# Scan layers of a ViT tower: a hardware loop over groups of sequences, and the same groups written out

## The chip, the cores and the metric

The kernel runs on one core of a Trainium2 chip. The time is device microseconds (us) of one execution. Before the change it is 4204.49 us, the median of three runs (4197.13 to 4205.1).

## The reference, cut to what matters

The tower embeds patches of 128 images, runs two layers of a linear recurrence over the 145 tokens of each, then attention and routed experts. The change lies in the recurrence:

```python
for i in range(2):                       # layers
    A = -jnp.exp(A_log[i])
    Bm = h_in @ W_B[i] + b_B[i]
    Cm = h_in @ W_C[i] + b_C[i]
    dt = jax.nn.softplus(h_in @ W_dt[i] + b_dt[i])
    a = jnp.exp(dt[..., None] * A)
    u = (dt * h_in)[..., None] * Bm[:, :, None, :]
    _, h = jax.lax.associative_scan(_combine, (a, u), axis=1)   # h[t] = a[t] h[t-1] + u[t]
    y = jnp.einsum('bln,bldn->bld', Cm, h) + D_skip[i] * h_in
    y = jax.nn.gelu(y, approximate=False) @ W_mix[i] + b_mix[i]
    h_in = h_in + layernorm(y) * ln_g[i] + ln_b[i]
return h_in @ W_dec + b_dec
```

## The kernel before

The 128 sequences are taken in 43 groups of three (435 columns), and each group passes both layers, so there are 86 steps. A step has 128 x 16 states for its columns, done in 8 pairs of 128 states: TensorE spreads dt and dt*x over the states, ScalarE makes the decay a by an exp, VectorE multiplies by B and scans, GpSimd multiplies by C, and TensorE sums over the states. Buffers are rings of two (PSUM) and four (SBUF), handed on by counting semaphores. The step's preparation (norm, dt, B, C) and its end (gelu, mix, norm, decode) run on the other engines, spread between the pairs of the neighbouring steps. A round is two such steps. Rounds 3 to 41, that is 39 rounds of 16 pairs, are the body of a hardware loop on every engine, in which each wait is for a value worked out from the loop's counter in a register; the rounds before and after it are written out, with waits for constants. SyncE's loads and stores of the groups are in a loop of their own.

Of the kernel before, what the change touches and what calls it, by code (L numbers as in the profile page):

```python
# [24 lines left out]
def at_least(eng, sem, value):  # L25

    if isinstance(value, int) and value <= 0:
        return
    eng.wait_ge(sem, value)  # L29
# [233 lines left out]
def ssm_layers(nc, prm, ident, proj_dram, h1_dram, ngroup=NGROUP):  # L263

    with ExitStack() as ctx:
# [60 lines left out]
        with nc.Block() as block:  # L326
# [18 lines left out]
            @block.sync  # L345
            def _(sp):
                for dst, src in loads:
                    sp.dma_start(dst, src).then_inc(loaded, 16)
# [314 lines left out]
        BEFORE_LOOP = MM_PRE[0] + MM_POST[0] + MM_PRE[0] + MM_PRE[1] + MM_POST[0] + MM_PRE[0]  # L663
        PER_ROUND = sum(MM_POST) + sum(MM_PRE)

        def rounds(eng, run):

            n = ngroup
            run(None, None, (0, 0, 0), 0)
            run((0, 0, 0), None, None, MM_PRE[0])  # L670
            run(None, (0, 0, 0), (0, 1, 1), MM_PRE[0])
            run((0, 1, 1), None, (1, 2, 0), 2 * MM_PRE[0] + MM_POST[0])
            run((1, 2, 0), (0, 1, 1), (0, 3, 2), 2 * MM_PRE[0] + MM_POST[0] + MM_PRE[1])

            def round_of(i, taken, ahead):
                run((0, 2 * i - 1, i), (1, 2 * i - 2, i - 2), (1, 2 * i, i - 1), taken)
                run((1, 2 * i, i - 1), (0, 2 * i - 1, i), (0, 2 * i + 1, i + 1) if ahead else None,
                    taken + MM_POST[1] + MM_PRE[1])

            round_of(2, BEFORE_LOOP, True)  # L680
            with eng.Fori(3, n - 1) as i:
                round_of(i, (i - 2) * PER_ROUND + BEFORE_LOOP, True)
            taken = BEFORE_LOOP + (n - 3) * PER_ROUND
            round_of(n - 1, taken, False)
            taken += PER_ROUND - MM_PRE[0]
            run(None, (1, 2 * n - 2, n - 2), (1, 2 * n - 1, n - 1), taken)
            run((1, 2 * n - 1, n - 1), None, None, taken + MM_POST[1] + MM_PRE[1])
            run(None, (1, 2 * n - 1, n - 1), None, taken + MM_POST[1] + MM_PRE[1])
# [22 lines left out]
        @block.sync  # L711
        def _(sp):
            start = lambda g: min(G * g, B - G) if isinstance(g, int) else G * g

            def patches_from(g, k):
                return proj_dram[:, :, bass.ds(start(g) + k, 1), :].rearrange("d w o h -> d w (o h)")

            def load(g):
                at_least(sp, h0c_mm, g)
                for k in range(G):  # L720
                    sp.dma_start(patches_of(h0, k), patches_from(g, k)).then_inc(h0_in, 16)

            def again(g):
                at_least(sp, dec_mm, g)
                for k in range(G):
                    sp.dma_start(patches_of(h0_again, k), patches_from(g, k)).then_inc(again_in, 16)

            def store(g):
                sp.wait_ge(out_made, g + 1)
                sp.dma_start(h1_dram[:, bass.ds(start(g), G), :], outb[:, :, :]).then_inc(out_stored, 16)  # L730

            load(0)
            again(0)
            for g in range(1, 4):
                load(g)
            with sp.Fori(0, ngroup - 5) as g:
                store(g)
                again(g + 1)
                load(g + 4)
            for g in range(ngroup - 5, ngroup):  # L740
                store(g)
                if g + 1 < ngroup:
                    again(g + 1)
                if g + 4 < ngroup:
                    load(g + 4)
            sp.wait_ge(out_stored, 16 * ngroup)

        @block.tensor
        def _(pe):
            def run(pairs, post, pre, taken):  # L750
# [4 lines left out]
                for j in range(PAIRS):  # L755
# [27 lines left out]
                    if here("dec", j, post):  # L783
                        post1_pe_dec(pe, post[1], post[2], at["dec"])

            rounds(pe, run)

        @block.scalar
        def _(act):
# [27 lines left out]

            act.preload_act_table_set(EXP_LN_SET)
            rounds(act, run)

        @block.vector
        def _(dve):
            def run(pairs, post, pre, taken):
                at = taken_in(post, pre, taken)
                for j in range(PAIRS):
                    if pairs is not None:
                        scan_pair(dve, pairs[0], pairs[1], j)
                if pre is not None:
                    dve.wait_ge(mm_free, at["b"] + 1)

            rounds(dve, run)
# [1169 lines left out]
```

## Time and profile before

| what | us |
|---|---|
| time, median of 3 | 4204.49 |
| the profiled execution's own time | 4206.55 |
| its span | 4204.8 |
| PE busy | 3551.2 |
| VectorE busy | 2912.7 |
| ScalarE busy | 2537.2 |
| GpSimd busy | 2189.8 |

The span in 40 equal slices of 105.1 us (busy tenths; PEclk is the granted TensorE clock in tenths of full speed). The scan layers are the block of nines on DVE, from the fourth slice into the 25th:

```profile
PE   7995888888888888888888874899999999986998
DVE  4443999999999999999999984344544444434555
PEclk9996999999999999999999995898989989978999
```

The costliest two groups of VectorE, one instruction of each for a pair (busy us, mean ns of one, then the idle time of the engine just before them and what ended most of it):

```profile
L501 DVE TENSOR_TENSOR_SCAN h_ring<-a,dx_ps 128x870 f32<-128x870 f32 x688 | 1353.0, 1967 | 130.7 <-DVE dx_ps L494 120.7
L494 DVE TENSOR_TENSOR dx_ps<-dx_ps,b_st 128x870 f32<-128x870 f32 x688 | 720.3, 1047 | 79.0 <-PE dx_ps L445 79.0
```

### The profile page before, as it was taken

Reading aid. Unit: us, or ns where it says so; the run is one execution under the profiler, and the core shown is the slowest. Engines: PE = TensorE matmul, PEld = TensorE weight load, DVE = VectorE, ACT = ScalarE, POOL = GpSimd, SP = SyncE. Lnnn points to the kernel's source line nnn. Section 1 sums busy time; section 2 is a strip of 40 time slices with the busy share of each in tenths; the row PEclk is TensorE's granted clock in tenths of the full one; section 3 lists DMA queues with packets and bytes.
Section 4 is the critical chain, followed back from the end, with each engine's and each line's share of the span. In section 5 each row is a group of like instructions: output and inputs, shape, how many; then the busy total and the mean of one; then the engine's idle time right before and its main releaser. Section 6 shows DMA issues by size and latency. Waiting matters only on the chain. (4 is left out here: it accounts for less than half of the span.)

```text
span 4204.8 us, 91587 instructions
## 1 busy us (share of the span) xinstructions
PE 3551.2 (84%) x29335; PEld 1812.5 (43%) x29336; DVE 2912.7 (69%) x3982; ACT 2537.2 (60%) x4742; POOL 2189.8 (52%) x1574
## 2 busy tenths in 40 slices
PE   7995888888888888888888874899999999986998
PEld 4661222222222222222222221566666666665787
DVE  4443999999999999999999984344544444434555
ACT  2343777777777777777777762455545555533444
POOL 0002777777777777777777771133323333333444
PEclk9996999999999999999999995898989989978999
DMA  6531011111111111111111102011111111102222
GB/s 264 227 130 21 9 13 15 16 14 13 13 13 13 13 13 13 13 17 15 13 13 13 13 9 74 20 36 37 36 36 37 37 36 37 34 30 73 79 79 68
DMA packets 479950, 173.24 MB, mean 41 GB/s; under 512 B 403118, under 2 KB 464849, under 8 KB 475504
## 3 DMA queue, kind: packets, MB, share of 16 engines
q1 hardware_dynamic: 458976, 127.30, 14.1%
q0 software_dynamic: 14128, 38.06, 2.5%
q10 hardware_dynamic: 6624, 4.75, 0.4%
q8 instruction: 159, 2.61, 0.3%
q14 instruction: 63, 0.52, 0.0%
HBM read 120.32 MB, written 52.16 MB: 41 GB/s over the span
## 5 line engine op out<-in xcount | busy, mean ns | idle before, releaser
L509 POOL TENSOR_TENSOR hc<-h_ring,c_st 128x870 f32<-128x870 f32 x688 | 1288.8, 1876 | 513.4 <-DVE h_ring L501 446.3
L501 DVE TENSOR_TENSOR_SCAN h_ring<-a,dx_ps 128x870 f32<-128x870 f32 x688 | 1353.0, 1967 | 130.7 <-DVE dx_ps L494 120.7
L445 PE MATMUL dx_ps<-dtx,spread 32*128 32x435 f32 x2752 | 693.8, 581 | 346.4 <-DVE h_ring L501 346.0
L486 ACT ACTIVATE a<-dt_ps,a_neg 128x432 f32<-128x432 f32 x1376 | 778.2, 618 | 260.7 <-PE dt_ps L445 253.1
L494 DVE TENSOR_TENSOR dx_ps<-dx_ps,b_st 128x870 f32<-128x870 f32 x688 | 720.3, 1047 | 79.0 <-PE dx_ps L445 79.0
L445 PE MATMUL dt_ps<-dt,spread 32*128 32x435 f32 x2752 | 746.9, 582 | 0.7 <-POOL dt L569 0.4
L1281 DVE TENSOR_REDUCE mx<-s_ps 128x4 f32<-128x580 f32 x320 | 243.7, 762 | 556.5 <-PE s_ps L1250 555.6
L445 PEld LDWEIGHTS dx_ps<-dtx,spread 32*128 32x128 f32 x2752 | 208.4, 184 | 826.4 <-DVE h_ring L501 731.8
L1356 POOL TENSOR_TENSOR oT<-o_sb,rec 128x290 f32<-128x290 f32 x128 | 99.8, 802 | 513.9 <-ACT rec L1348 513.9
L476 PE MATMUL y_ps<-hc,gather 128*32 128x435 f32 x2752 | 328.6, 549 | 16.6 <-POOL hc L509 16.6
L1250 PE MATMUL s_ps<-k_sb,q_sb 32*128 32x145 f32 (+1 forms) x4096 | 267.2, 314 | 41.7 <-ACT p_tail L1309 22.5
L1883 ACT ACTIVATE hidT<-h_ps,b_col 128x128 f32<-128x128 f32 x608 | 173.4, 368 | 199.8 <-PE h_ps L1874 199.8
L1846 POOL DMA_INDIRECT out_dram<-res_c,target x152 | 164.0, 1079 | 239.4 <-DVE res_c L1904 234.5
L1250 PE MATMUL s_ps<-q_sb,k_sb 32*32 32x145 f32 (+1 forms) x4096 | 271.0, 322 | 11.6 <-issue 9.7
L445 PEld LDWEIGHTS dt_ps<-dt,spread 32*128 32x128 f32 x2752 | 247.3, 185 | 33.4 <-ACT a L486 29.0
L1250 PEld LDWEIGHTS s_ps<-k_sb,q_sb 32*128 32x128 f32 (+1 forms) x4096 | 189.4, 154 | 144.9 <-issue 125.7
L139 PE MATMUL acc<-pix,w_t 128*128 128x512 f32 (+1 forms) x528 | 223.9, 514 | 0.0
L1250 PEld LDWEIGHTS s_ps<-q_sb,k_sb 32*32 32x32 f32 (+1 forms) x4096 | 190.6, 158 | 47.5 <-issue 43.7
L1874 PE MATMUL h_ps<-tT_c,w_of 128*128 128x128 f32 x1216 | 177.3, 289 | 35.0 <-DVE tT_c L1857 32.3
L1527 POOL DMA_INDIRECT rows<-rows_b,where_int x160 | 159.4, 996 | 72.6 <-issue 43.3
L1309 ACT ACTIVATE p_main<-s_ps 128x580 f32<-128x580 f32 x256 | 166.2, 650 | 39.7 <-PE s_ps L1250 36.5
L227 ACT ACTIVATE pix<-tp 128x512 f32<-128x512 f32 (+1 forms) x132 | 68.9, 522 | 185.4 <-PE tp L153 185.2
(292 smaller groups left out, 5930.8 us busy)
## 6 DMA issues: line engine op xcount, KB each, us to landing
slab<-in_x_dram SPq DMA_DIRECT2D x11, 4992.0 KB, 18.1
rows_c<-rows SPq DMA_DIRECT2D x152, 129.0 KB, 2.0
h<-outb SPq DMA_DIRECT2D x43, 217.5 KB, 2.0
hT<-h SPq DMA_DIRECT2D x32, 290.0 KB, 3.1
h<-proj SPq DMA_DIRECT2D x129, 71.5 KB, 3.6
h_again<-proj SPq DMA_DIRECT2D x129, 71.5 KB, 3.6
proj<-res POOLq DMA_DIRECT2D x11, 832.0 KB, 11.4
hW<-h SPq DMA_DIRECT2D x32, 256.0 KB, 3.2
```

Source lines behind the costliest of these rows:

```text
L139: ins = pe.matmul(acc[:, blk % 2, 0:nph * P], w_t[:, k, :], pix[blk % 2][:, k, 0:nph * P], start=(k == 0), stop=(k == KC - 1))
L445: return pe.matmul(out, spread[32 * r:32 * (r + 1), q, :, :].rearrange("d e n -> d (e n)"), src[32 * r:32 * (r + 1), :], start=True, stop= ...
L476: ins = pe.matmul(y_ps[32 * r:32 * (r + 1), 0:T], gather[:, q, :], hc[i % RING][:, k, :], start=False, stop=(j == PAIRS - 2), skip_group_c ...
L486: nc.scalar.activation(a[r][:, k, :, 1:L], dt_ps[:, k, 0:T].rearrange("d (g l) -> d g l", g=G)[:, :, 1:L], ACT.Exp, scale=a_neg[:, l, 4 * ...
L494: nc.vector.tensor_tensor(u.rearrange("p (k t) -> p k t", k=2), dx_ps[j % 2][:, :].rearrange("p (k t) -> p k t", k=2)[:, :, 0:T], b_st[l][ ...
L501: nc.vector.tensor_tensor_scan(h[r][:, :, :].rearrange("p k t -> p (k t)"), a[r][:, :, :, :].rearrange("p k g l -> p (k g l)"), u, 0.0, AL ...
L509: nc.gpsimd.tensor_tensor(hc[r][:, :, :], h[r][:, :, :], c_st[l][:, :].rearrange("p (o t) -> p o t", o=1).broadcast_to([P, 2, T]), ALU.mul ...
L1250: ins = pe.matmul(out, left[ring][rows32, k, i, (P if u == Q else 0):(LP if u == Q else P)], right[ring][rows32, k, i, 0:L], start=True, s ...
L1281: nc.vector.tensor_reduce(mx[ring % 2][:, QUERIES[n], :].rearrange("p (g k c) -> p g k c", k=SETS, c=HD)[:, 2 * s:2 * s + 2, :, 0], s_ps[: ...
L1309: nc.scalar.activation(dst[:, 2 * s:2 * s + 2, :], s_ps[:, 2 * s:2 * s + 2, 0:HALF], ACT.Exp).then_inc(e_made, 1)
L1874: ins = pe.matmul(h_ps[r % 2][:, c * P:(c + 1) * P], w1_of[r % 2][:, c * P:(c + 1) * P], tT[r % 2][:, :], start=True, stop=True)
L1883: ins = nc.scalar.activation(hidT[r % 2][:, c * P:(c + 1) * P], h_ps[r % 2][:, c * P:(c + 1) * P], ACT.Gelu_apprx_tanh, bias=b1_col[:, bas ...
```

## The change

The hardware loop over rounds 3 to 41 becomes a Python loop, so the rounds are written out on TensorE, VectorE, ScalarE and GpSimd; the loop of SyncE over the groups is written out too. The work, its order on each engine, the tiles and the values waited for are the same; the values are now constants of the instructions.

```diff
@@ rounds(eng, run) @@
-            round_of(2, BEFORE_LOOP, True)
-            with eng.Fori(3, n - 1) as i:
-                round_of(i, (i - 2) * PER_ROUND + BEFORE_LOOP, True)
+            for i in range(2, n - 1):
+                round_of(i, BEFORE_LOOP + (i - 2) * PER_ROUND, True)
             taken = BEFORE_LOOP + (n - 3) * PER_ROUND
             round_of(n - 1, taken, False)
@@ block.sync @@
-            with sp.Fori(0, ngroup - 5) as g:
-                store(g)
-                again(g + 1)
-                load(g + 4)
-            for g in range(ngroup - 5, ngroup):
+            for g in range(ngroup):
                 store(g)
                 if g + 1 < ngroup:
                     again(g + 1)
```

## Rows read from the trace of the kernel before

**Rows 1.** VectorE's timeline: start us, us, instruction, idle before; loop's edges and beyond.

```profile
507.48 1.97 DVE L501 TENSOR_TENSOR_SCAN h_ring<-a,dx_ps 128x870 f32<-128x870 f32 x1
...
2463.93 1.97 DVE L501 TENSOR_TENSOR_SCAN h_ring<-a,dx_ps 128x870 f32<-128x870 f32 x1 [0.20 <-DVE dx_ps L494]
...
2511.33 1.97 DVE L501 TENSOR_TENSOR_SCAN h_ring<-a,dx_ps 128x870 f32<-128x870 f32 x1
```

**Rows 2.** VectorE's waits, 509 to 2470 us: total us, times, longest us.

```profile
DVE h_ring L501 <- DVE dx_ps L494: 120.7, 585, 0.2
DVE h_ring L501 <- ACT a L486: 7.7, 39, 0.2
```

**Rows 3.** Busy time by engine in two stretches, one before the loop, one inside.

```profile
core 0: us, PE busy (x) PEld busy (x) DVE busy (x) ACT busy (x) POOL busy (x), PEclk, DMA share, GB/s
462.00:509.00 47.00, 42.89 (x226) 14.20 (x224) 46.42 (x32) 37.90 (x65) 37.95 (x25) 1.00 0.15 15
...
1000.00:1600.00 600.00, 491.98 (x2706) 163.03 (x2702) 560.68 (x383) 461.06 (x780) 461.31 (x288) 1.00 0.13 13
```

## The prediction

> VectorE bounds the scan layers: it is busy 560.68 of 600 us inside the loop, more than any other engine, and 46.42 of 47 us where the rounds are written out [rows 3]. What it lacks in the loop is its own. Each of the 624 scans there (39 rounds of 16 pairs) starts about 0.2 us after the multiply ahead of it, 128.4 us in all; 39 of them are put down to ScalarE, with the same gap [rows 2]. In the rounds already written out that gap is gone although the same dependence is waited for, so I take it for the cost of a wait whose value comes from a register, on the engine that sets the pace.
>
> [...]
## The result, and the profile after

| | before | after |
|---|---|---|
| time, median of 4, us | 4201.81 (4197.13 to 4205.1) | 4111.09 (4100.67 to 4113.74) |
| the profiled span, us | 4204.8 | 4112.1 |
| instructions in the profile | 91587 | 86063 |

The ratio after to before is 0.9758, 95% interval 0.9735 to 0.9782: 2.4% faster, 90.7 us by the medians.

The slice strips of the changed kernel, as the three of before were shown:

```profile
PE   7995899999999998999999984999999999976998
DVE  4442999999999999999999973344444444434555
PEclk9995999999999999999999975899999999968999
```

TensorE is denser, since the same matmuls are done in less time, and VectorE's last scan of these layers starts at 2473.11 us, where it started at 2562.66. The two costliest groups of VectorE (busy us, mean ns of one, then the idle time before them and its main releaser):

```profile
L501 DVE TENSOR_TENSOR_SCAN h_ring<-a,dx_ps 128x870 f32<-128x870 f32 x688 | 1352.7, 1966 | 23.5
L494 DVE TENSOR_TENSOR dx_ps<-dx_ps,b_st 128x870 f32<-128x870 f32 x688 | 720.4, 1047 | 91.1 <-PE dx_ps L445 89.6
```

The instructions took what they took before (1352.7 us after 1353.0, 720.4 after 720.3). The idle time before the scans fell from 130.7 to 23.5 us. That before the multiplies rose from 79.0 to 91.1 us, for VectorE now waited for TensorE at some places.

VectorE's timeline of the changed kernel at the ends of the same 624 pairs as in [rows 1], and at two places between (start us, us, instruction, idle before):

```profile
512.92 1.97 DVE L501 TENSOR_TENSOR_SCAN h_ring<-a,dx_ps 128x870 f32<-128x870 f32 x1
...
1193.82 1.97 DVE L501 TENSOR_TENSOR_SCAN h_ring<-a,dx_ps 128x870 f32<-128x870 f32 x1
1199.03 1.07 DVE L494 TENSOR_TENSOR dx_ps<-dx_ps,b_st 128x870 f32<-128x870 f32 x1 [3.24 <-PE dx_ps L445]
1200.13 1.97 DVE L501 TENSOR_TENSOR_SCAN h_ring<-a,dx_ps 128x870 f32<-128x870 f32 x1
...
1500.29 1.97 DVE L501 TENSOR_TENSOR_SCAN h_ring<-a,dx_ps 128x870 f32<-128x870 f32 x1
1502.17 1.04 DVE L494 TENSOR_TENSOR dx_ps<-dx_ps,b_st 128x870 f32<-128x870 f32 x1
1503.25 1.97 DVE L501 TENSOR_TENSOR_SCAN h_ring<-a,dx_ps 128x870 f32<-128x870 f32 x1
...
2374.31 1.97 DVE L501 TENSOR_TENSOR_SCAN h_ring<-a,dx_ps 128x870 f32<-128x870 f32 x1
```

The 624 pairs run from 512.92 to 2374.31 us: 1861.39 us, where [rows 1] gave 1956.45. So 95.06 us came off there. From one scan to the next it is now 2.96 us (1500.29 to 1503.25), with no gap ahead of the scan. But at 1193.82 the next scan came 6.31 us later, and VectorE waited 3.24 us for TensorE.

All starts of scans were read out of the timeline. Of the 687 distances 641 are 2.96 or 2.97 us, and five belong to the first steps and the last one, as before. 37 are 3.10 to 3.12 us, about 0.15 us too long. One is 3.40. Three are 6.3 us (after 476.99, 1193.82 and 1862.82 us). These 41 all stand at the same pair of a round, one in each of the 41 rounds from 2 to 42; the three of 6.3 us are in rounds 2, 17 and 31. In the kernel before, the one round of these that was written out, round 2, has the late scan too: 3.10 us, where its neighbours are 2.96. The 624 pairs have 36 of the short ones, the one of 3.40 and two of 6.3: 36 x 0.15 + 0.44 + 2 x 3.34 = 12.5 us over 624 times the undisturbed 2.963 us, which is 1848.9, and together the 1861.4 that was measured.

The rest of the span hardly matters: it started the first scan 2.0 us later, lost 3.4 us ahead of the 624 pairs (3.3 of them the fall at 476.99), and took 3.2 us less after the last scan. 95.06 - 2.0 - 3.4 - 0.1 + 3.2 is the difference of the spans, 92.7 us.

The waits of VectorE in the changed kernel, 509 to 2470 us (us in total, times, longest), answer to [rows 2]:

```profile
DVE dx_ps L494 <- PE dx_ps L445: 34.2, 4, 27.4
```

Both rows of [rows 2], 128.4 us, are gone. What is left is the 27.4 us that also stood ahead of the last step before, and 6.8 us of waits for TensorE. Busy time by engine in three stretches of the changed kernel, in the columns of [rows 3]; the first two are those of [rows 3], and a shorter one follows:

```profile
462.00:509.00 47.00, 42.88 (x210) 13.93 (x208) 43.26 (x31) 35.94 (x62) 34.77 (x22) 0.93 0.15 15
1000.00:1600.00 600.00, 548.27 (x2840) 182.69 (x2836) 589.07 (x402) 481.17 (x815) 481.30 (x300) 0.99 0.15 15
...
470.00:472.00 2.00, 1.26 (x13) 0.46 (x10) 1.97 (x3) 1.97 (x3) 1.85 (x2) 1.00 0.01 4
472.00:474.00 2.00, 1.76 (x7) 0.66 (x8) 2.00 (x2) 1.99 (x3) 1.92 (x3) 1.00 0.00 0
474.00:476.00 2.00, 2.00 (x7) 0.54 (x4) 1.97 (x2) 1.88 (x4) 2.00 (x2) 0.61 0.00 0
476.00:478.00 2.00, 2.00 (x7) 0.63 (x10) 1.97 (x2) 0.62 (x1) 1.95 (x2) 0.50 0.00 0
478.00:480.00 2.00, 2.00 (x9) 0.50 (x2) 0.96 (x1) 0.00 (x0) 0.46 (x1) 0.50 0.00 0
480.00:482.00 2.00, 2.00 (x10) 0.41 (x8) 0.00 (x0) 0.62 (x1) 1.41 (x1) 0.68 0.00 0
```

TensorE was short of work at 470 to 472 us (1.26 of 2 us busy); from 474 us its granted clock fell to 0.50 of full clock for some 7 us (0.61, 0.50, 0.50 and 0.68 in four stretches of 2 us, which is 6.8 us at half clock). It was then busy all the time, and VectorE ran dry at 480 to 482 us (0.00). The other two distances of 6.3 us have the same falls: the trace's clock is at 0.50 for 6.83 us each from 474.5, 1191.3 and 1860.3 us. Inside the loop of before every stretch of 4 us from 508 to 2464 us had a granted clock of 1.00. TensorE was not idle ahead of the fall in round 2, but 3.02 of 4 us busy.

### The profile page after: what moved, and what is told of

It reads as the page before. It is cut to its first block and busy times, and to the rows that moved or that the text cites. A ratio compares the mean times of both kernels' runs of the same rounds, so it can differ in the third digit from the quotient of the medians.

```text
span 4112.1 us, 86063 instructions
## 1 busy us (share of the span) xinstructions
PE 3651.3 (89%) x29335; PEld 1849.4 (45%) x29336; DVE 2916.8 (71%) x3982; ACT 2536.7 (62%) x4742; POOL 2182.2 (53%) x1574
## 3 DMA queue, kind: packets, MB, share of 16 engines
q8 instruction: 227, 3.72, 0.4%
## 5 line engine op out<-in xcount | busy, mean ns | idle before, releaser
L501 DVE TENSOR_TENSOR_SCAN h_ring<-a,dx_ps 128x870 f32<-128x870 f32 x688 | 1352.7, 1966 | 23.5
L486 ACT ACTIVATE a<-dt_ps,a_neg 128x432 f32<-128x432 f32 x1376 | 778.9, 618 | 160.2 <-PE dt_ps L445 148.3
L445 PE MATMUL dt_ps<-dt,spread 32*128 32x435 f32 x2752 | 834.0, 585 | 0.7 <-POOL dt L569 0.4
L494 DVE TENSOR_TENSOR dx_ps<-dx_ps,b_st 128x870 f32<-128x870 f32 x688 | 720.4, 1047 | 91.1 <-PE dx_ps L445 89.6
L445 PEld LDWEIGHTS dt_ps<-dt,spread 32*128 32x128 f32 x2752 | 292.5, 186 | 101.9 <-ACT a L486 97.6
```

Of the source, the lines that this page charges most:

```text
L445: return pe.matmul(out, spread[32 * r:32 * (r + 1), q, :, :].rearrange("d e n -> d (e n)"), src[32 * r:32 * (r + 1), :], start=True, stop= ...
L486: nc.scalar.activation(a[r][:, k, :, 1:L], dt_ps[:, k, 0:T].rearrange("d (g l) -> d g l", g=G)[:, :, 1:L], ACT.Exp, scale=a_neg[:, l, 4 * ...
L494: nc.vector.tensor_tensor(u.rearrange("p (k t) -> p k t", k=2), dx_ps[j % 2][:, :].rearrange("p (k t) -> p k t", k=2)[:, :, 0:T], b_st[l][ ...
L501: nc.vector.tensor_tensor_scan(h[r][:, :, :].rearrange("p k t -> p (k t)"), a[r][:, :, :, :].rearrange("p k g l -> p (k g l)"), u, 0.0, AL ...
```

## What the traces show: where a wait sits

The packed traces hold more than the diff, for they give, with each instruction, the semaphore that it waits for. (They give it as a number; it is named here by what adds to it: dx_spread by TensorE's dx product, u_made by the multiply, a_made by the exp, scanned by the scan, hc_made by GpSimd's product.) In all eight traces each of the 688 multiplies and each of the 688 scans waits for one semaphore. What else the kernel waits for ahead of them is on separate instructions, on none of which the profile counts VectorE as busy. One pair inside the loop of before (start us, us, instruction):

```
1500.16  1.05  TENSOR_TENSOR (multiply)   waits for dx_spread   adds to u_made
1501.24  0.05  FUSED_REGOPS               waits for u_made
1501.34  0.02  EVENT_SEMAPHORE            waits for hc_made
1501.40  1.97  TENSOR_TENSOR_SCAN         waits for a_made      adds to scanned
```

In 390 of the 624 pairs of the loop it is so. In the other 234, three of eight, an ALU_OP of 0.04 us stands in the place of the EVENT_SEMAPHORE and waits for a_made, and the scan waits for hc_made. The scan starts 0.20 us after the multiply's end in the first kind and 0.22 us in the second. One pair of the changed kernel:

```
1500.40  0.05  EVENT_SEMAPHORE            waits for hc_made and a_made
1502.17  1.05  TENSOR_TENSOR (multiply)   waits for dx_spread   adds to u_made
1503.25  1.97  TENSOR_TENSOR_SCAN         waits for u_made      adds to scanned
```

All 688 scans of the changed kernel wait for u_made, and so do the 64 of before that were written out already; they start 0.03 us after the multiply's end. Where u_made's wait went in the loop is also seen in the view of its line in before (count, ns at least, in the median and at most, first and last start us):

```profile
L499 DVEq FUSED_REGOPS  x624: 46/46/53, 510.4 to 2463.8; - x156
```

L499 is the line of the wait for a_made, the one after u_made's. u_made is the scan's wait for the multiply just ahead of it on the same engine, the one that comes last. Written out, the scan itself waits for it; in the loop an instruction ahead of the scan does, which by its name works on registers and by its line on the value of the next wait. So the diff changed two things at once: where the values come from, and where the last wait sits.

**Theory A:** the gap is the price of the place of that wait. **Rival B:** it is the price of a wait for a register's value. **Rival C:** the loop itself, or the registers of the other engines, slow the stage. C is half dead by the traces: the gap, 0.20 or 0.22 us, is there before each of the 624 scans, not at the loop's branch.

## The experiments

The first four ran on one chip, with the kernel before at 4214.92 us (4196.18 to 4228.55) there.

### The loop kept, the wait put on the scan (loop_wait_on_scan)

```diff
@@ scan_pair of the kernel before @@
-            dve.wait_ge(u_made, c + 1)
             dve.wait_ge(a_made, 2 * c + 2)
             at_least(dve, hc_made, c - RING + 1)
+            dve.sem_inc(tick, 1)
+            dve.wait_ge(u_made, c + 1)
```

Nobody waits for the new semaphore `tick`. In the trace of this run all 688 scans wait for u_made, as they do in the changed kernel, and the other two waits are on `tick`'s increment and ahead of it; one pair in the loop (start us, us, instruction):

```
1503.22  0.05  FUSED_REGOPS
1503.32  0.05  EVENT_SEMAPHORE            waits for a_made and hc_made   adds to tick
1504.36  1.05  TENSOR_TENSOR (multiply)   waits for dx_spread            adds to u_made
1505.44  1.97  TENSOR_TENSOR_SCAN         waits for u_made               adds to scanned
```

In three pairs of eight an ALU_OP ahead of the EVENT_SEMAPHORE waits for a_made.

> The loop of before is kept on every engine, with values from registers. Only VectorE's order of waits before the scan is changed: the waits for ScalarE and GpSimd come first, on a small semaphore instruction, and the wait for VectorE's own multiply rides on the scan itself; in before it sits on a register instruction ahead of the scan. Theory A (the 0.2 us is the price of where the wait sits): the scans in the loop come every 2.96 to 2.98 us in place of 3.135, and the kernel takes 4095 to 4120 us. Rival B (it is the price of a wait for a register's value, wherever it sits): 3.135 us stays, and 4195 to 4215 us. Rival C (the loop itself or the other engines' register waits): also about 4200 us.

Measured: 4098.51 us, ratio 0.9733 (0.9681 to 0.9784). VectorE's timeline of this run, inside the loop (start us, us, instruction; no idle time is noted, as the scan starts 0.03 us after the multiply's end):

```profile
1501.39 1.05 DVE L495 TENSOR_TENSOR dx_ps<-dx_ps,b_st 128x870 f32<-128x870 f32 x1
1502.48 1.97 DVE L503 TENSOR_TENSOR_SCAN h_ring<-a,dx_ps 128x870 f32<-128x870 f32 x1
1504.36 1.04 DVE L495 TENSOR_TENSOR dx_ps<-dx_ps,b_st 128x870 f32<-128x870 f32 x1
1505.44 1.97 DVE L503 TENSOR_TENSOR_SCAN h_ring<-a,dx_ps 128x870 f32<-128x870 f32 x1
```

2.96 us from scan to scan, in a loop, with every value from a register, and in three pairs of eight with one instruction more than in the loop of before. Theory A holds; B and C fall.

Two more things stand in this trace. Inside the loop ScalarE's waits are those of before, and no scan there is more than 0.03 us late apart from one of 3.06 us in the loop's first round. In round 2, which is written out, there is one fall of the clock, with 6.31 us to the next scan.

### Written out, the wait put ahead (written_wait_ahead)

```diff
@@ scan_pair of the changed kernel @@
-            dve.wait_ge(u_made, c + 1)
-            dve.wait_ge(a_made, 2 * c + 2)
             at_least(dve, hc_made, c - RING + 1)
+            dve.wait_ge(a_made, 2 * c + 2)
+            dve.wait_ge(u_made, c + 1)
```

In the trace of this run 684 of the 688 scans then wait for hc_made (the first four for a_made), and the wait instruction ahead of them, at the line of u_made's wait, has u_made and a_made. One pair, and the view of that line (L500):

```
1501.90  1.05  TENSOR_TENSOR (multiply)   waits for dx_spread            adds to u_made
1502.98  0.05  EVENT_SEMAPHORE            waits for u_made and a_made
1503.08  1.97  TENSOR_TENSOR_SCAN         waits for hc_made              adds to scanned
```

```profile
L500 DVEq EVENT_SEMAPHORE  x688: 21/50/50, 364.2 to 2522.8; - x172
```

> The changed kernel, all written out with constants, but on VectorE the wait for its own multiply is moved off the scan, onto a wait instruction ahead of it, and the scan carries the wait for GpSimd. Theory A (place of the wait): the gap of about 0.2 us comes back for all 688 pairs, the scans come every 3.11 to 3.14 us, and the kernel takes 4205 to 4235 us, as slow as the loop or slower though no wait is for a register. Rival B (register values): nothing changes, 4100 to 4115 us.

Measured: 4163.83 us, ratio 0.9891 (0.9856 to 0.9925). VectorE's timeline of this run:

```profile
1500.02 1.97 DVE L501 TENSOR_TENSOR_SCAN h_ring<-a,dx_ps 128x870 f32<-128x870 f32 x1
1501.90 1.05 DVE L494 TENSOR_TENSOR dx_ps<-dx_ps,b_st 128x870 f32<-128x870 f32 x1
1503.08 1.97 DVE L501 TENSOR_TENSOR_SCAN h_ring<-a,dx_ps 128x870 f32<-128x870 f32 x1
1504.96 1.04 DVE L494 TENSOR_TENSOR dx_ps<-dx_ps,b_st 128x870 f32<-128x870 f32 x1
1506.14 1.97 DVE L501 TENSOR_TENSOR_SCAN h_ring<-a,dx_ps 128x870 f32<-128x870 f32 x1
```

The scans come every 3.06 us, 0.10 us later than with the wait on the scan, and no register is involved. The scan starts 0.13 us after the multiply's end, where it was 0.03. B's time (4100 to 4115) is out. But A's size was too large: 0.10 us of the loop's 0.173 came back, not all. The rest, 0.07 us, is seen only in the loop, where the misplaced wait is on a register instruction (FUSED_REGOPS, 0.05 us) with one more instruction between it and the scan. In three pairs of eight that one is a second register instruction (ALU_OP, 0.04 us), and their periods are 3.147 us in the mean; in the other five it is a wait instruction (EVENT_SEMAPHORE, 0.02 us), and they are 3.129. So register instructions may cost something behind a wait that is met last. That is the author's estimate from these periods; no run isolates it. VectorE leaves slack here, and the late scans and the falls of rounds 2, 17 and 31 are not in this trace, with ScalarE as in the changed kernel.

### VectorE alone written out (only_vector_written)

```diff
@@ rounds, of the kernel before, with written=True for VectorE alone @@
+            if written:
+                for i in range(3, n - 1):
+                    round_of(i, (i - 2) * PER_ROUND + BEFORE_LOOP, True)
+            else:
             with eng.Fori(3, n - 1) as i:
```

> Only VectorE's rounds 3 to 41 are written out; TensorE, ScalarE, GpSimd and SyncE keep the loop. If VectorE's own gap is the whole gain: 4095 to 4120 us. If the other engines' register waits take part of it: between 4125 and 4200 us. The written-out kernel lost about 10 us to three stretches at half TensorE clock; if they come from VectorE's faster pace and TensorE's pause ahead of the mix product, they can come here too.

Measured: 4088.26 us, ratio 0.97 (0.9657 to 0.9744), with the scans 2.96 us apart. One of its four executions took 6141.44 us, which nothing here explains, and which the ratio leaves out. VectorE alone brings all of the gain, and more than was expected. Its 624 pairs took 1849.55 us (511.27 to 2360.82), 11.8 us less than in the changed kernel, without a fall of the clock between rounds 3 and 41 or a scan more than 0.03 us late, apart from one of 3.06 us at 526.09. In round 2, which is written out on every engine, there is one fall, as in the changed kernel. So the other engines, written out, cost something.

### All but VectorE written out (all_but_vector_written)

The same edit, with written=True for TensorE, ScalarE and GpSimd, and not for VectorE.

> TensorE, ScalarE and GpSimd are written out over rounds 3 to 41; VectorE and SyncE keep the loop. If VectorE's own gap is the whole gain: no change, 4195 to 4210 us, and 3.135 us from scan to scan. If the other engines' waits for registers had a share: faster by at least 15 us.

Measured: 4204.17 us, ratio 0.9978 (0.9958 to 0.9998). VectorE's waits in this run, 509 to 2470 us:

```profile
DVE h_ring L501 <- DVE dx_ps L494: 120.7, 585, 0.2
DVE h_ring L501 <- ACT a L486: 7.8, 39, 0.2
```

These are the rows of [rows 2] again, to 0.1 us. Three engines freed of the loop and its registers bring at most 0.4%, and nothing in the stage: its scans took 2199.55 us from first to last, in before 2199.51.

### The late scans and the falls of the clock: ScalarE's wait (written_again, written_exp_wait_on_it)

The same misplacement can go the other way. The exp that makes `a` waits for TensorE's spread of dt, which comes last, and for a scan four pairs back, long done: of the waits of more than 0.15 us ahead of the exps of the changed kernel, 277 (148.3 us) ended with the spread and one (2.8 us) with a scan. In the loop of before all 1248 exps waited for the spread themselves. Written out, the first exp of each pair waited for the old scan (684 of 688), and the wait for TensorE stood on an instruction ahead. The records of one pair each (start us, instruction):

```
loop:         1502.87 FUSED_REGOPS     waits for scanned     1503.33 exp  waits for dt_spread
written out:  1508.39 EVENT_SEMAPHORE  waits for dt_spread   1508.86 exp  waits for scanned
```

The view of the line of the wait for the spread in the changed kernel:

```profile
L485 ACTq EVENT_SEMAPHORE  x684: 17/17/17, 372.1 to 2467.9; - x171
```

```diff
@@ decay of the changed kernel @@
-            at_least(act, scanned, c - RING + 1)
             for k in range(2):
                 x, q = quarter(j, k)
                 act.wait_ge(dt_spread, 2 * c + k + 1)
+                if k == 0:
+                    at_least(act, scanned, c - RING + 1)
```

In the trace of the kernel with this edit all 1376 exps wait for the spread, and the wait for the old scan is ahead (an EVENT_SEMAPHORE at 1497.00 us, its exp at 1497.46).

On another chip the kernel before took 4209.22 us. The changed kernel ran beside the turned one, both fully written out, with the same number of instructions (86063) and the same code brought in (3.72 and 0.81 MB).

> The changed kernel itself, as the mark for the run beside it on the same chip. In its first profile 17 or so scans came 0.14 us late and three pauses of 3.3 us fell at half TensorE clock; I expect the same order of both again, and a ratio to before of 0.974 to 0.978.

> The changed kernel with one order of waits turned on ScalarE: the first exp of each pair carries the wait for TensorE's spread of dt, which comes last, and the wait for an old scan goes on the wait instruction ahead; in the changed kernel it is the other way round, and in the loop of before the exp carried the wait for TensorE. Theory A (place of the wait, on ScalarE too): the 0.05 to 0.07 us that each exposed exp lost come back, the scans that were 0.14 us late are gone or fewer than 5, and with the shorter pause of TensorE ahead of the mix product most of the falls of the clock between rounds 3 and 41 go too: 5 to 20 us less than the changed kernel on the same chip. Rival D (the late scans and the falls of the clock come with the longer program itself, as its code has to be brought in): late scans and falls as often as in the changed kernel, within 3 us of it.

Measured: 4116.3 us (ratio 0.9784, 0.9761 to 0.9806) for the changed kernel and 4095.16 us (ratio 0.973, 0.9704 to 0.9755) with the exp's wait turned. The ratio of the changed kernel is just above the range that was expected, and the gain of the turned one just above its own (21.1 us by the medians). The changed kernel again had 37 scans late by 0.15 us (not 17 or so), one by 0.44, and three falls, again one flaw at the same pair of each round and the falls in the same rounds, 2, 17 and 31. With the wait turned, of 687 distances 683 are 2.96 or 2.97 us; the other four belong to the first steps and the last one. ScalarE's timeline in the same round of both, exps only; first the changed kernel on this chip, then the turned one (start us, us, instruction, idle before):

```profile
1228.08 1.13 ACT L486 ACTIVATE a<-dt_ps,a_neg 128x432 f32<-128x432 f32 x2 [0.42 <-PE dt_ps L445]
...
1234.19 1.12 ACT L486 ACTIVATE a<-dt_ps,a_neg 128x432 f32<-128x432 f32 x2
1235.94 1.13 ACT L486 ACTIVATE a<-dt_ps,a_neg 128x432 f32<-128x432 f32 x2
```

```profile
1218.00 1.13 ACT L487 ACTIVATE a<-dt_ps,a_neg 128x432 f32<-128x432 f32 x2 [0.36 <-PE dt_ps L445]
...
1224.11 1.11 ACT L487 ACTIVATE a<-dt_ps,a_neg 128x432 f32<-128x432 f32 x2
1225.79 1.14 ACT L487 ACTIVATE a<-dt_ps,a_neg 128x432 f32<-128x432 f32 x2
```

The first exp waited 0.42 us in one and 0.36 in the other; the last came 1.75 us after the one before it and 1.68. Only 0.06 or 0.07 us for each exp that really waits, but two of them ahead of the gelu make it, the mix product and what follows on TensorE some 0.13 us late. TensorE's pause ahead of the mix product, in round 2 of the changed kernel as it first ran, and then of the turned one:

```profile
471.86 1.00 PE L610 MATMUL mm_ps<-gelu,w_mixc 128*128 128x435 f32 x2 [0.72 <-ACT gelu L604]
```

```profile
470.37 1.00 PE L611 MATMUL mm_ps<-gelu,w_mixc 128*128 128x435 f32 x2 [0.53 <-ACT gelu L605]
```

In all rounds from 2 to 42 it was 0.72 or 0.73 us in the changed kernel (once 0.85), and 0.53 to 0.55 us in the turned one. VectorE's waits for TensorE's dx, 430 to 2390 us, in the changed kernel on this chip, and then in the turned one:

```profile
DVE dx_ps L494 <- PE dx_ps L445: 10.5, 5, 3.2
```

```profile
DVE dx_ps L495 <- PE dx_ps L445: 0.4, 1, 0.4
```

Busy time in the turned one (the columns of [rows 3]):

```profile
470.00:474.00 4.00, 3.21 (x11) 1.45 (x12) 3.97 (x3) 3.97 (x7) 3.92 (x4) 1.00 0.00 0
474.00:478.00 4.00, 4.00 (x22) 1.10 (x21) 3.97 (x4) 1.98 (x4) 2.92 (x3) 1.00 0.00 0
478.00:482.00 4.00, 3.92 (x27) 1.45 (x26) 3.93 (x4) 3.00 (x7) 3.74 (x3) 1.00 0.02 4
1000.00:1600.00 600.00, 542.65 (x2870) 181.79 (x2867) 593.07 (x406) 486.00 (x824) 486.12 (x305) 1.00 0.15 15
```

No fall is left, and the stage from first to last scan took 2090.4 us (364.18 to 2454.58) against 2107.9 (364.69 to 2472.63): 17.5 us less. Rival D, the supply of the longer program, falls: the code is as long.

## Why the prediction was right in size and wrong in its cause

The prediction said 4098 us, in a range of 4088 to 4120; the changed kernel took 4111.09 us. The saving was sized nearly right whatever its cause, since it was read off the scans' distances in the loop and in the rounds that were already written out.

- **VectorE bounds the stage, and the gap before its scan goes: right.** Before, each of the 624 scans in the loop started 0.2 us after the multiply, 128.4 us in all; after, none does. The distance of scans went from 3.135 to 2.963 us wherever nothing disturbed it, as in the rounds that were written out before.

- **The gap taken for "the cost of a wait whose value comes from a register": wrong, and this is the step that failed.** The main cause is where the last wait sits. In the loop, the scan's wait for its own engine's multiply was on a register instruction ahead of the scan; written out, it was on the scan. With the loop and all registers kept and only that wait moved onto the scan, the kernel took 4098.51 us, 0.9733 of before. With everything written out in constants, and that wait moved ahead of the scan, the distance went back up to 3.06 us and the kernel to 4163.83 us. The trace of before shows two changes where the diff shows one, for it has both the loop's rounds and written-out ones. From the multiply's end to the scan it is 0.03 us when the scan carries this wait, with constants or registers, and 0.13 us, with constants, when an instruction ahead carries it. In all 688 pairs of that run the instruction ahead is recorded 0.04 us after the multiply's end; in the pair shown above it takes 0.05 us, and the scan starts another 0.04 us later. Why this costs 0.10 us that the other order does not is not shown.

- **The gain was VectorE's own: right.** VectorE alone written out gave 4088.26 us, 0.97 of before; all the others without it gave 4204.17 us, 0.9978.

- **The saving in the loop's 624 pairs, 0.173 us each, 108 us in all: too large by 13 us.** 95 us came off there. 36 scans 0.15 us late, one 0.44 us late, and two stretches at half TensorE clock that cost 3.34 us each give 12.5 us back; a third such stretch in round 2, ahead of these pairs, gives back 3.3 more.

- **"The other engines keep up", read from the written-out round ahead of the loop: nearly, and that round of the kernel before already had the scan late by 0.14 us (3.10 us) that then came in each round.** The prediction allowed some 10 us for the supply of instructions. Its sum doesn't carry this through: 4204.49 less 108 is 4096.5 us, and 4106.5 with the allowance, and 4098 was forecast. The allowance had about the right size and the wrong cause, which is luck. Written out, ScalarE's exp no longer carried its wait for TensorE, the opposite of what happened on VectorE; each exposed exp came 0.06 us later, which made TensorE late at the mix product and one scan in each round late by 0.15 us. With only that order of waits turned, in a program just as long, the late scans and the falls were gone and the kernel took 4095.16 us beside 4116.3 us for the changed kernel on the same chip.

- **The way to the other side, a lower clock of TensorE through the whole stage, as it would be 91% busy: did not happen.** From 1000 to 1600 us the granted clock was 0.99 with TensorE 548.27 us busy. The falls were not from high duty: with VectorE alone written out TensorE was as busy (366.00 us from 600 to 1000 us, 365.61 in the changed kernel) and its clock never fell between rounds 3 and 41. They came behind a short stretch in which TensorE had less work (in round 2 it was busy 1.26 of 2 us). TensorE's pause ahead of the mix product was 0.72 or 0.73 us in each of the 41 rounds but one of 0.85; with ScalarE's order of waits turned it was 0.53 to 0.55, and with the loop kept and only VectorE's wait moved 0.57 or 0.58 us in all rounds of the loop but the first (0.66), and neither had a fall in rounds 3 to 41. Why 3 rounds in 41 were hit is open: the other 38 had the same pause, and round 2 of the kernel before had one of 0.71 us and no fall. Nor is less work alone enough: with everything written out and VectorE's wait ahead of the scan, TensorE was busy 2.54 of 4 us from 470 to 474 us, less than the changed kernel's 3.02, and its clock did not fall behind it.

## What to carry to other kernels

Of several waits ahead of an instruction, the one that comes last in time should ride on the instruction itself, above all that for the same engine's instruction just ahead: here the scan then started 0.03 us after the multiply, and 0.13 to 0.22 us after it otherwise. The order in the source and registers both shifted where it landed here, so look in the trace at which instruction has which wait, and not only at the diff, engine by engine: the same edit mended VectorE and spoiled ScalarE. A loop with registers need not be written out for this: with the wait on the scan it was as fast as the written-out kernel, within the intervals (0.9733 and 0.9758 of before).

When a change takes the slack out of the bounding engine, look for what a delay of 0.1 us on the next one does then: here it cost 17.5 us, by a scan late at one place of each round and a fall of the clock in three of them.

## What was not expected of the hardware

- A wait on an instruction ahead, met last, cost 0.10 us on VectorE for each scan (3.06 against 2.96 us) and 0.06 us on ScalarE for each exposed exp (0.42 against 0.36 us of idle time). With the wait on the scan it starts 0.03 us after the multiply's end, whether the value came from a constant or a register (2.96 us from scan to scan in both).
- With the wait ahead, in the loop, a second register instruction in the place of a wait instruction went with 0.02 us more (periods of 3.147 and 3.129 us); no run isolates it.
- A pause of TensorE of 0.72 or 0.73 us, in a stage where it is 91% busy (548.27 of 600 us), was followed in 3 rounds of 41 by 6.83 us at a granted clock of 0.50, the same rounds when the kernel was run again, and each time this cost the stage 3.3 us.
